# Unread fp32 products on TensorE in two waits of a mixture-of-experts routing

## What was changed

TensorE's program gets two bursts of products of the 128 x 128 identity with itself, in fp32, into a PSUM tile that the first up products write anew: 14 ahead of the id products' wait and 18 behind the id products. Nothing reads them, and they wait for no semaphore. The code runs once in each mixture.

```diff
+            def hold(count):
+
+                for _ in range(count):
+                    pe.matmul(pup[1][0][:, 0:P], g.ident[:, :], g.ident[:, :], start=True, stop=True)
+
+            hold(14)
             per_slot(pid[:, 0:W], lambda m, ki: token_col[0:m, ki, :], ids_found, [(spread, 1), (spread, 2)])
+
+            hold(18)
 
             def turn_rows(t):
```

## The computation

```python
gate_logits = xt @ gate_w
w, idx = jax.lax.top_k(gate_logits, 2)
w = jax.nn.softmax(w, axis=1)
comb = jnp.zeros((T, E)).at[jnp.arange(T)[:, None], idx].add(w)
for e in range(E):
    h = jax.nn.silu(xt @ W1[e]) * (xt @ W3[e])
    out = out + h @ W2[e] * comb[:, e:e + 1]
```

## Where the time went without the edit

| what | value |
|---|---|
| time, median of 3 runs | 2036.45 us (2036.27 to 2036.78) |
| profiled execution: its time, its span | 2042.4 us, 2038.8 us |
| TensorE products, busy | 1753.8 us, 86% of the span |
| VectorE, ScalarE, GpSimd busy | 70%, 54%, 28% |
| mean granted TensorE clock, whole span | 0.921 |
| granted TensorE clock, 359.0 to 364.3 us (id products, mixture 1) | 0.50 |
| granted TensorE clock, 382.3 to 600 us (slots of mixture 1) | 1.00 |

### One profiled run, no edit

The page is one execution under the profiler, slowest core; times in us unless marked ns, Lnnn a source line. Parts: engine busy times, 40 slices in busy tenths (PEclk is TensorE's granted clock), DMA queues, the critical chain, the costliest instruction groups (busy, mean ns, idle before and its releaser), DMA issues. The chain is left out here.

```text
span 2038.8 us, 38441 instructions
## 1 busy us (share of the span) xinstructions
PE 1753.8 (86%) x12926; PEld 1642.3 (81%) x12926; DVE 1420.5 (70%) x2654; ACT 1093.2 (54%) x1814; POOL 578.4 (28%) x364
## 2 busy tenths in 40 slices
PE   6898696899993749699999987999996787499997
PEld 4696596899993636699999987999994577499997
DVE  4564666788885565899999985555553299656664
ACT  2332333689881314577767754666663244356674
POOL 0110211354440000324242302444420055034552
PEclk9898897899996869899999987999998789689999
DMA  1220224478621410100000023444112121424432
GB/s 55 74 82 19 72 85 135 134 219 256 175 34 41 131 60 0 59 21 29 15 28 14 15 103 126 147 131 149 26 18 52 34 72 57 155 76 127 129 80 45
DMA packets 54232, 167.22 MB, mean 82 GB/s; under 512 B 7264, under 2 KB 34272, under 8 KB 46528
## 3 DMA queue, kind: packets, MB, share of 16 engines
q1 hardware_dynamic: 30128, 134.94, 19.0%
q0 software_dynamic: 18240, 24.92, 7.0%
q10 hardware_dynamic: 5776, 6.24, 0.9%
HBM read 144.18 MB, written 23.28 MB: 82 GB/s over the span
## 5 line engine op out<-in xcount | busy, mean ns | idle before, releaser
L1640 PE MATMUL mix_pup<-mix_rows_t,mix_up 128*128 128x128 f32 x4432 | 518.9, 278 | 2.8 <-ACT mix_rows_t L1701 2.8
L1640 PEld LDWEIGHTS mix_pup<-mix_rows_t,mix_up 128*128 128x128 f32 x4432 | 511.2, 194 | 4.7 <-ACT mix_rows_t L1701 4.7
L1953 DVE TENSOR_TENSOR mix_down<-mix_w_down,mix_down 128x2048 fp32r<-128x2048 f32 (+1 forms) x95 | 202.3, 2129 | 161.4 <-ACT mix_down L1736 160.1
L2026 POOL DMA_INDIRECT slot_out<-mix_y,mix_ids x95 | 154.1, 1622 | 401.9 <-ACT mix_y L1710 272.8
L2017 POOL DMA_INDIRECT mix_rows<-slot_rows,mix_ids x95 | 205.6, 2164 | 184.7 <-DMA slot_rows<-mix_xn 75.6
L77 PE MATMUL mix_pout<-mix_down,mix_h_t 128*128 128x256 f32 x702 | 206.2, 294 | 2.7 <-ACT mix_y L1710 1.5
L79 PE MATMUL mix_pout<-mix_down,mix_h_t 128*128 128x256 f32 x702 | 198.3, 282 | 0.0
L78 PE MATMUL mix_pout<-mix_down,mix_h_t 128*128 128x256 f32 x702 | 198.2, 282 | 0.0
L1075 ACT CAST heads_att_t<-heads_turned 128x512 fp32r<-128x512 f32 (+1 forms) x352 | 132.2, 461 | 107.9 <-PE heads_turned L1023 107.9
L1565 ACT COPY mix_up<-mix_w_up 128x1800 f32 (+2 forms) x95 | 160.5, 1689 | 35.0 <-issue 34.2
L1736 ACT CAST mix_down<-mix_w_down 128x2048 fp32r (+1 forms) x95 | 167.5, 1763 | 11.6 <-PE mix_pout L79 11.6
(11 more groups left out here) (341 smaller groups left out, 3792.9 us busy)
## 6 DMA issues: line engine op xcount, KB each, us to landing
mix_w_down<-in_w_down SPq DMA_DIRECT2D x24, 1024.0 KB
mix_w_up<-in_w_up SPq DMA_DIRECT2D x16, 1028.0 KB, 5.2
mix_w_up<-in_w_up SPq DMA_DIRECT2D x8, 2048.0 KB, 7.7
att_adj<-in_adj_rows SPq DMA_DIRECT2D x22, 704.0 KB, 4.1
mix_w_up<-in_w_up SPq DMA_DIRECT2D x8, 1536.0 KB, 6.4
spread_adj<-in_adj_t SPq DMA_DIRECT2D x11, 704.0 KB, 4.0
heads_mask<-in_adj_rows SPq DMA_DIRECT2D x11, 704.0 KB, 4.1
gat_adj<-in_adj_t SPq DMA_DIRECT2D x11, 704.0 KB, 4.1
```

The costliest lines, as they stand in the source:

```text
L1640: ins = pe.matmul(pup[b][k][:, (m - m0) * P:(m - m0 + 1) * P], up[u][:, w:w + P], rows_t[u][:, c, :], start=(c == 0), stop=(c == DC - 1))
L1953: dve.tensor_tensor(low[:, :].unsqueeze(1), weights.down[:, bass.ds(own_side, 1), 0:KH * D], high[:, :].bitcast(F32).unsqueeze(1), ALU.sub ...
L2026: pool.indirect_dma_start(out=acc[:, :], out_offset=bass.IndirectOffsetOnAxis(ap=ids[:, j:j + 1], axis=0), in_=y[u][:, :], in_offset=None, ...
```

## On the chip

New time over old: 0.9981, so close to no change.

The change takes 2033.72 us (2028.52 to 2037.23) against 2037.62 us (2035.14 to 2040.75) for the kernel before, run beside it; the ratio is 0.9981, interval 0.9972 to 0.9989.

What follows compares the result with a forecast made beforehand. TensorE was taken to bound each mixture from slot 0's up products on, so a later or slower first slot costs time. Gains of 0, 1.8 plus about 1, and about 2 us sum to 4.8 us: 2031.7 us, range 2027 to 2036.4.

Steps and rivals of the forecast that it cites:

- That the 18 need a high clock ahead of them, or hold up the first rows: Behind the id products: the 18 take 4.2 to 6.8 us against waits of 3.62, 5.83 and 3.37 us; low start delays rows.
- The forecast's way to a slower kernel: All three mixtures: id products drop the clock, the 18 end 2.5 to 4 us late: 2041 us; slower given 0.05.
- First mixture, forecast 0: The 14 end some 7 us early, the clock falls; 2.6 us won is lost to 18 ending 2.4 to 3.2 late.
- Second mixture, forecast 2.8 us: Slot 0's up products at full clock win 1.8 us, and earlier ids about 1 us.
- about 1 us of earlier ids: Second mixture, ahead of the gather: id products run near full speed after the 14, winning about 1 us.
- Third mixture, forecast 2 us: About 2 us won; the gain of ids up to 1.7 us earlier is used up by the 18.
- A forecast of the same kind that fell: First mixture, 42 for 14: ids about 0.9 us earlier, rows turned 1 to 2.7 us earlier; 0.9970 to 0.9978.

## Review

### Why the prediction came out right, and which of its terms did not

**The outcome.** 2031.7 us was forecast, 4.8 us less, and 3.9 us less was measured (2033.72 against 2037.62 us, ratio 0.9981, interval 0.9972 to 0.9989), inside the forecast range of 2027 to 2036.4 us and shorter, as forecast. The main cause is TensorE's clock. In each mixture the token-expert pairs are worked off in slots of 128 rows: 22 id products of few columns find the tokens of every slot, the rows of slot 0 are fetched and turned, and then slot 0's up products begin. The 18 unread products behind the id products bring the clock from 0.50 to 1.00 of full speed before the first rows are turned, so slot 0's up products take 3.84, 7.41 and 5.62 us in the three mixtures in place of 6.35, 9.24 and 7.77 us, 6.5 us less. From there to the end of a mixture TensorE stands idle in three waits only, two of 0.46 us and one of 0.8 to 1.1 us, the same before and after. So the gain goes into the time, less what the burst holds up and what the clock costs later: 6.49 + 0.91 (the first row turns) - 2.00 (rows turned later) - 1.58 (slot 1) = 3.8 us.

**What of the closeness is luck.** The mixtures were forecast at 0, 2.8 and 2 us less and measured at 0.6 more, 0.8 less and 3.6 less. The sum came within 1 us of the forecast because the misses of the second and the third nearly cancel. Single profiles also scatter: from the ranking to the end of slot 0's up products the three mixtures together took 75.46 us with the change, and 77.42 and 74.82 us in two other kernels that run the same instructions there, against 80.86 and 79.85 us in two kernels without the bursts. Every pair says shorter, by 2.4 to 6.0 us.

**That the 18 need a high clock ahead of them, or hold up the first rows: right.** With the 18 alone the up products ran at full clock, but the 18 started low behind id products of 4.88 us and held the third mixture's rows up by 3.1 us; the kernel took 0.9999 (0.9990 to 1.0008) of the time before. With the 14 alone the first up products started low again, and it took 0.9990 (0.9981 to 0.9998). So by the times the 14 are needed beside the 18: the intervals of the 18 alone and of the change just part. That the 18 are needed beside the 14 is shown by the trace, 1.4 us less up to the end of slot 0's up products against 5.4 us, and not by the times, whose intervals overlap. The forecast's way to a slower kernel, 18 products that end 2.5 to 4 us late in each mixture and up products that still start low, did not come about: the rows were turned 1.8 us later, 0.3 us earlier and 0.5 us later, and the up products ran at full clock.

**First mixture, forecast 0: measured 0.6 us slower.** That the 14 end too early there (7.84 us before the id products), that the clock falls again and that the 18 are late was right. They were 1.8 us late and not the 2.4 to 3.2 us forecast, with 2.8 us won by turn and up products, so 1.0 us was won; then 1.6 us went in slot 1.

**Second mixture, forecast 2.8 us: measured 0.8 us.** The step "about 1 us of earlier ids" failed in size. The ids came 0.54 us earlier (11.19 us after the ranking in place of 11.73), since the clock fell within the id products, whose second half took 2.53 us and the first 1.40 us. And it is not the ids that GpSimd's first gather waits for there, but the stored rows, before (line 2017) and after (line 2025):

```profile
1236.36 1.47 POOL L2017 DMA_INDIRECT mix_rows<-slot_rows,mix_ids  x1 [75.62 <-DMA slot_rows<-mix_xn]
1234.61 1.39 POOL L2025 DMA_INDIRECT mix_rows<-slot_rows,mix_ids  x1 [75.30 <-DMA slot_rows<-mix_xn]
```

It is issued 13.74 us after the ranking in place of 14.21, and the first rows are turned 0.31 us earlier, right behind the 18, which took 6.39 us there. With the 14 alone they were turned 0.75 us earlier. Another 1.6 us went in slot 1.

**Third mixture, forecast 2 us: measured 3.6 us.** Ids 1.5 us earlier, 18 products that use that up and 2.15 us from the up products came about; the 1.6 us on top are slot 1's up products, 7.25 us in the profile before and 5.62 us after.

**What the prediction left out: the clock behind slot 0.** Its sum has no term for the up products of slot 1, as if they ran alike before and after. But 22 share products, of 60 or 76 columns, which give every slot row its weight, stand between the two slots, and in some mixtures the clock falls in or behind them, for 1.6 us: once in the profile before, twice after. With 21 of the share products left out and fp32 products of about the same length in their place, slot 1 showed no fall in any of six mixtures, and with the change the kernel then took 0.9972 (0.9962 to 0.9982) of the time before. With the share products run twice the clock fell in all three mixtures, in two of them while TensorE was busy without a gap (clock 0.78 and 0.71), and 8.9 us were lost. So in the profiled executions part of the gain was given back one slot later. Whether the change makes that fall more frequent stays open: it came in 5 of 9 mixtures with the 18 products ahead and in 1 of 6 without them, too few to tell.

**A forecast of the same kind that fell.** With 42 products in place of 14 in the first mixture the clock was up when the id products began, and was lost within them (1.44 us for their first half, 2.54 us for the second). The 18 then took 6.12 us, and the kernel 0.9982 (0.9973 to 0.9991) of the time before, as with the change. Bridging the wait is not enough when the products behind it lose the clock again.

### What to carry to other kernels

Where dense fp32 work begins right behind a wait, compare the first pass' time with the second's, and read the granted clock of both: half the low time is what a filler ahead can win, and only if the engine then stays busy to the end of the stage. Count the filler's own cost from a low start (18 products took 4.2 us by rate and 5.70 to 6.85 us in fact), against the wait that it has to fit, in each stage of its own. Follow the clock past the point of the change, since it can be lost again further on, as in or behind the share products here.

### What the runs showed of the hardware

The granted clock fell while TensorE was busy without a gap. With the share products run twice, the 44 of the first mixture kept TensorE busy for 6.24 of 6.24 us at a mean clock of 0.78, where the fp32 products of 128 columns in place of the 22 kept 1.00 over their 2.27 us. And with the change TensorE was busy for 13.00 of 13.00 us from 1757 to 1770 us, turning tokens and scoring them with products of 8 columns, at 0.50 throughout. The Trainium skill, "TensorE: Matmul & The Clock Gate", section "HAM oscillation — how this bites in real kernels", puts falls of the clock down to idle gaps between bursts. This case's trace shows one without a gap, so a busy share of 100% is no proof of a full clock.

The moments at which the clock falls and rises vary between executions of the same instructions: with the same 14 ahead of them, the second half of the third mixture's id products and the 18 behind them took 1.60 and 5.70 us with the change, and 2.12 and 6.80 us in the kernel with the share products replaced, whose program is the same in this stretch. The Trainium skill, "TensorE: Matmul & The Clock Gate", Part 1, says that the point of the change depends on when the work lands and varies from run to run; these numbers agree. So a single profile of such a change can be off by a good part of its gain of 3.9 us: 1.1 us here, in one burst.
